# Start and ends of stages in a two-block transformer kernel: router sigmoid, low parts, warm products, projection order, LoRA operations

## The chip, the cores and the metric

The kernel runs on the 8 cores of one Trainium2 chip, one program on all of them and no exchange between them. Core c works on batch c // 2; both cores of a pair compute all 256 rows of their batch, and only the last attention and the last LoRA stage are done for the core's own 128 rows, which it writes. The time is the device time in microseconds (us) of the slowest core. Engines: PE is TensorE (matrix products), DVE is VectorE, ACT is ScalarE, POOL is GpSimd, SP issues the DMAs.

## The reference

x has shape (4, 256, 256), float32. Six blocks run one after the other, each on the layer norm of x:

```
x = x + 0.5 * moe(LN(x))        # 16 experts of 176 and a shared part of 352
x = x + rope_attention(LN(x))   # 16 heads of 16, rotary, causal
x = x + 0.5 * moe(LN(x))
x = x + 0.5 * lora(LN(x))       # x W^T + 8 LoRA experts of rank 16, top 2
x = x + masked_attention(LN(x)) # 16 query, 8 key heads, landmark mask
x = x + 0.5 * lora(LN(x))
```

The expert block: scores = sigmoid(x gate^T); the two best of four groups and then the four best experts are kept; their weights are scaled to sum 1. y = sum over experts of (silu(x W1^T) * (x W3^T) * weight) W2^T, plus a shared part without a weight. The LoRA block: probs = softmax(x gate^T), the top two are scaled to sum 1 and multiplied by 16; out = x W^T + sum over experts of weight * (x A_e^T) B_e^T. The mask of the last attention keeps a local window and the tokens with the best score of norm and diversity.

## The kernel before, in words

Each engine has a queue of its own, written out by hand in the order in which it runs; semaphores join them. An instruction that waits holds up everything behind it on its engine. `S["name"]` is a semaphore of a stage, `link(...)` on VectorE is an operation that the next one waits for, `link.free(...)` one that it doesn't.

**Precision.** A float32 product is done as three bfloat16 products: high times high, high times low, low times high. ScalarE casts the high part of a weight chunk (L1498), GpSimd subtracts the low part in three thirds of 128x256 (L1474): two thirds for the products up, the third for the product down. For chunk 1 (`BY_VECTOR`) VectorE casts (L1516) and subtracts the two thirds (L1520), and GpSimd its last third, placed behind chunk 0's. Chunk 12's low part is VectorE's alone. The high and low parts of both expert blocks are made in the first and kept in SBUF for the second. SP loads the 25 chunks of 384 KB into 10 buffers, so chunk c + 10 is loaded when chunk c is split.

**First expert stage** (`moe_vector`, `moe_scalar`, `moe_tensor` with `moe[0]`). VectorE takes statistics of x, GpSimd the root (L284), TensorE transposes (L342) and adds 2x into the output bank (L572), ScalarE and VectorE copy the transposes (L523, L394), and VectorE subtracts xT_lo (L399). TensorE then runs `first_up` for chunk 0: its high and low products with xT_hi, the router's logits (L590), and the products with xT_lo. For each chunk c follow `up_high(c + 1)`, `up_low(c)` (L595) and, three to four chunks behind, `down` (L647). ScalarE: high parts of chunks 0 and 2, 3 (`split(range(1, EARLY))` leaves out chunk 1), the sigmoid (L526), the load of silu's table (L527), and then silu (L531), the high part of g (L540) and one or two weight chunks in turn. VectorE runs the router (L454 to L500) with the first gated products (L407, L409) and their low parts (L421) in between. `keep_warm(n)` (L322) issues n products of 128x512 that nobody reads.

**Rotary attention** (`rope_*`, `core_*`). The core works in units of four heads and one tile of queries; tile 0 has one bank of P in a unit, tile 1 two. For each unit: scores (L881) and mask (L888), row maximum (L782), exponentials (L822), transposes of P (L905), their high part on ScalarE (L831) and low part on VectorE (L788), and the weighing with V (L927 to L931). Two units make a half of 128 columns of the output of one tile. `norm` (L796, L799) divides it, TensorE transposes it (L941), ScalarE copies it (L837), and `project` multiplies it with the projection's weights (L949) into `psP[q]`, onto x, which `add_x` has put there (L1118 or L1311). Halves come in the order (0,0), (1,0), (1,1), (0,1) as (tile, half). The second expert stage starts with the statistics of tile 1, then tile 0 (L382 to L387). Transposes of P go to three banks in turn, so from the fourth on they wait for the low part that reads the bank's last content.

**First LoRA stage** (`lora_*`): centring, transposes and logits, the two best logits (L1357), ranks by comparisons (L1366 to L1371), exponentials on ScalarE (L1396, L1399), the weights (L1370 to L1375), hw = hidden times weight (L1378), transposes of hw (L1438) and the product with B (L1441). **Masked attention** (`mark_*`): layer norm (`ln_vector`), GpSimd's root, the scaled ones and the mean (L1153, L1262), keys, values, queries, the mask, and the same core for one tile of queries, four units of two banks. **Last LoRA stage**: the same for one tile; `keep_warm(WARM_GATE)` stands between its products and the transposes of hw.

## Time and profile before

Three runs: 197.62, 197.82, 198.07 us, median 197.82.

| | |
|---|---|
| profiled execution | 198.23 us |
| its span, slowest core (7) | 196.4 us |
| spans of the 8 cores | 194.3 to 196.4 us |
| TensorE busy | 180.9 us, 92% |
| VectorE busy | 134.2 us, 68% |
| ScalarE busy | 108.2 us, 55% |
| GpSimd busy | 64.0 us, 33% |
| chain that ended last | TensorE 69%, VectorE 16%, ScalarE 6% |

All times of the trace are us from the start of a core's span; a row of an engine in order of time has the start, the length (of all its instructions, where it merges several, xN), engine, line, operation, what it writes and reads, and in brackets how long the engine sat idle before it and what ended that. Ends of matmuls are modelled: a product of 256 columns shows 0.27 us and the next starts 0.11 behind it. The chain is followed back from the last instruction.

### The profile page before, as it was taken

To read this page: it belongs to the slowest core of one execution; us is meant where nothing else is said; L and a number is where in the kernel's file an instruction comes from. 1 tells how busy PE (TensorE), PEld (TensorE's weight loads), DVE (VectorE), ACT (ScalarE), POOL (GpSimd) and SP (SyncE) were. 2 spreads that over 40 slices of the span, in tenths; PEclk is the share of its full clock that TensorE was granted. 3 is DMA by queue.
4 is the path that set the end of the run, shared out by engine and by line. 5 is a ranking of instruction groups with operands and counts; after the bars stand their busy time and mean duration, and the time that the engine had idled before them with its cause. 6 is when DMAs were issued, how large, how long until landed. Compare 5 with 4: busy or idle time off the path is not lost.

```text
span 196.4 us, 4258 instructions; the slowest of 8 cores (194.3 to 196.4 us)
## 1 busy us (share of the span) xinstructions
PE 180.9 (92%) x1600; PEld 139.7 (71%) x1600; DVE 134.2 (68%) x369; ACT 108.2 (55%) x252; POOL 64.0 (33%) x96
## 2 busy tenths in 40 slices
PE   7499999999998999898999999999999989899783
PEld 2378888888885455577578888888888747357651
DVE  1576879775858697998558559555557567788661
ACT  2369787676633567998636235333336404579320
POOL 0588999999990106000110000000000105700010
PEclk9789999999999999999999999999999999999998
DMA  5999985899300000000000000000000000000000
GB/s 97 286 305 312 342 246 175 235 237 306 150 0 3 0 0 0 5 0 3 0 5 0 3 0 0 3 0 0 3 2 0 3 0 0 0 0 3 5 0 28
DMA packets 4773, 13.55 MB, mean 69 GB/s; under 512 B 656, under 2 KB 1296, under 8 KB 4624
## 3 DMA queue, kind: packets, MB, share of 16 engines
q1 hardware_dynamic: 4752, 13.27, 23.2%
q8 instruction: 13, 0.21, 0.4%
q14 instruction: 8, 0.07, 0.1%
HBM read 13.14 MB, written 0.13 MB: 68 GB/s over the span
## 4 chain that ended last, share of the span: by engine, by line
PE 69%; DVE 16%; ACT 6%; issue 3%; DMA 2%; POOL 1%; SPq 0%; DVEq 0%; ACTq 0%; POOLq 0%
PE pp L595 31%; PE pp L647 15%; PE pp L322 4%; PE pp L1077 3%; DVE nmax L782 3%; DVE scratch L788 3%; ACT scratch L831 2%; DMA x<-in_x 2%; ACT scratch L822 2%; PE pp L1408 2%; PE pp L949 1%; PE pp L888 1%; PE pp L858 1%; PE pp L905 1%; PE pp L1268 1%
## 5 line engine op out<-in xcount | busy, mean ns | idle before, releaser
L1474 POOL TENSOR_TENSOR w_lo<-scratch,w_hi 128x256 bf16<-128x256 f32 x70 | 49.6, 745 | 2.1 <-DVE w_hi L1516 1.1
L595 PE MATMUL pp<-xT_hi,w_hi 128*128 128x256 bf16 x200 | 49.9, 273 | 0.4 <-DVE QKT L409 0.3
L595 PE MATMUL pp<-xT_lo,w_hi 128*128 128x256 bf16 x200 | 49.5, 272 | 0.0
L595 PE MATMUL pp<-xT_hi,w_lo 128*128 128x256 bf16 x200 | 42.1, 273 | 0.0
L531 ACT ACTIVATE silu<-pp 128x256 f32<-128x256 f32 x50 | 19.0, 381 | 30.7 <-PE pp L595 30.7
L409 DVE TENSOR_TENSOR QKT<-silu,pp 128x256 f32<-128x256 f32 x44 | 18.5, 420 | 21.2 <-ACT silu L531 21.0
L284 POOL TENSOR_TENSOR lnt<-lnt 128x2 f32<-128x2 f32 (+1 forms) x5 | 3.4, 681 | 89.5 <-DVE lnt L298 59.8
L647 PE MATMUL pp<-w_hi,ghi 128*128 128x256 bf16 x100 | 27.2, 272 | 0.5 <-DVE glo L421 0.4
L647 PE MATMUL pp<-w_hi,glo 128*128 128x256 bf16 x100 | 27.2, 272 | 0.0
L647 PE MATMUL pp<-w_lo,ghi 128*128 128x256 bf16 x100 | 27.2, 272 | 0.0
L421 DVE TENSOR_TENSOR glo<-g,ghi 128x256 bf16<-128x256 f32 x50 | 26.2, 524 | 1.3 <-ACT ghi L540 0.9
L540 ACT ACTIVATE ghi<-g 128x256 bf16<-128x256 f32 x50 | 20.6, 413 | 10.7 <-DVE g L414 8.6
L595 PEld LDWEIGHTS pp<-xT_hi,w_hi 128*128 128x128 bf16 x200 | 19.4, 98 | 3.7 <-ACT xT_hi L523 0.6
L414 DVE TENSOR_TENSOR g<-QKT,pp 128x256 f32<-128x256 f32 x44 | 18.2, 414 | 5.1 <-PE pp L671 5.1
L595 PEld LDWEIGHTS pp<-xT_lo,w_hi 128*128 128x128 bf16 x200 | 19.6, 99 | 2.3
L595 PEld LDWEIGHTS pp<-xT_hi,w_lo 128*128 128x128 bf16 x200 | 19.6, 98 | 2.3
L1498 ACT ACTIVATE w_hi<-scratch 128x768 bf16<-128x768 f32 x24 | 20.0, 836 | 1.4 <-DMA scratch<-in_wall 1.3
L822 ACT ACTIVATE scratch<-pp,nmax 128x256 f32<-128x256 f32 (+1 forms) x48 | 17.6, 496 | 2.7 <-DVE nmax L782 2.6
L322 PE MATMUL pp<-w_hi 128*128 128x512 bf16 x62 | 16.5, 379 | 0.0
L782 DVE TENSOR_REDUCE nmax<-pp 128x4 f32<-128x1024 f32 (+1 forms) x12 | 12.4, 1040 | 2.8 <-PE pp L888 2.8
L788 DVE TENSOR_TENSOR scratch<-pp,scratch 128x512 bf16<-128x512 f32 x20 | 13.0, 685 | 0.9 <-ACT scratch L831 0.8
L905 PE MATMUL pp<-cf,scratch 128*128 128x128 f32 x80 | 11.8, 276 | 1.4 <-DVE scratch L788 1.3
(200 smaller groups left out, 291.4 us busy)
## 6 DMA issues: line engine op xcount, KB each, us to landing
scratch<-in_wall SPq DMA_DIRECT2D x25, 384.0 KB, 6.5
wm<-in_wmisc SPq DMA_DIRECT2D x1, 2312.0 KB, 13.8
cf<-in_const_f SPq DMA_DIRECT2D x1, 353.0 KB, 7.1
x<-in_x SPq DMA_DIRECT2D x2, 128.0 KB, 3.0
cb<-in_const_bf SPq DMA_DIRECT2D x1, 224.0 KB, 7.2
out<-x_own SPq DMA_DIRECT2D x1, 128.0 KB, 1.9
cf<-in_const_f SPq DMA_DIRECT2D x1, 72.0 KB, 3.8
gate<-in_gate SPq DMA_DIRECT2D x1, 16.0 KB, 4.2
```

The lines of the kernel that those rows point to most:

```text
L322: nc.tensor.matmul(ps, src[:, 0:P], src[:, P:P + 512], start=True, stop=True)
L409: nc.vector.tensor_tensor(u_s[n % (2 * SLOTS)], silu_s[n % SLOTS], h3(n), ALU.mult).then_inc(S["h_free"], 1)
L421: nc.vector.tensor_tensor(glo_s[s], g_s[n % SLOTS], ghi_s[s], ALU.subtract).then_inc(S["glo"], 1)
L531: nc.scalar.activation(silu_s[n % SLOTS], h1(n), ACT.Silu).then_inc(S["silu"], 1)
L540: nc.scalar.activation(ghi_s[n % G_SLOTS], g_s[n % SLOTS], ACT.Copy).then_inc(S["ghi"], 1)
L595: return nc.tensor.matmul((h1(c), h3(c))[m], w[:, at], xs[:, k * SEQ:(k + 1) * SEQ], start=first, stop=last, skip_group_check=(c == 0 or S ...
L647: mm = nc.tensor.matmul(psY[q], tile(g[s], q, P), w[:, at], start=False, stop=(c == CH - 1 and n == 2), skip_group_check=True)
L782: nc.vector.tensor_reduce(m, src.rearrange("p a (c k) -> p a c k", c=2), axis=AX, op=ALU.max, negate=True).then_inc(S["nmax"], 1)
L788: nc.vector.tensor_tensor(PT_lo[m % 4], psPT[m % 3], PT_hi[m % 4], ALU.subtract).then_inc(S["PT_lo"], 1)
L822: e = nc.scalar.activation(Pr[q][:, (2 * a + c) * nk:(2 * a + c + 1) * nk], psS[q][:, a * 512 + c * nk:a * 512 + (c + 1) * nk], ACT.Exp, b ...
L1474: nc.gpsimd.tensor_tensor(w_lo[:, at], tile(w_stage[c % STAGES], m), w_hi[:, at], ALU.subtract).then_inc(w_lo_done, 1)
L1498: nc.scalar.activation(w_hi[:, c * CW:(c + 1) * CW], w_stage[c % STAGES], ACT.Copy).then_inc(w_hi_done, 1)
```

## The change

- `moe_vector`: VectorE subtracts both xT_lo ahead of `split_high` (the cast of chunk 1), not behind it.
- `moe_scalar`: in the first expert stage the high part of chunk 3 is moved behind the sigmoid and the load of silu's table.
- `moe_tensor`: `WARM_FIRST` is 2 instead of 4, the two `WARM_CHUNK` products are gone, and for chunk 1 `up_low(1)` comes ahead of `up_high(2)`.
- The core: in the masked attention the last bank of P goes to `bank[3]` and waits for no low part. In the rotary attention `add_x` for tile 1 comes ahead of the weighing of the unit before. The projection is issued in halves of one tile: all those of the tile that isn't last, then the last tile's.
- `mark_vector`: variance plus epsilon ahead of both centrings.
- `lora_vector`: the reduction of the ranks ahead of the wait for ScalarE; the sum is scaled by 1/16 in the addition; the multiplication of the exponentials by 16 and the reciprocal is gone, and hw is multiplied by the reciprocal as a column in the same operation.

```diff
-WARM_CHUNK, WARM_WEIGH, WARM_GATE, WARM_FIRST, WARM_UNIT = 2, 2, 6, 4, 1
+WARM_GATE, WARM_FIRST, WARM_UNIT = 6, 2, 1
...
-            split_high()
             for k in range(KT):
                 dve.wait_ge(S["xhi"], k + 1)
                 dve.wait_ge(S["xtf"], KT)
                 nc.vector.tensor_tensor(tile(xT_lo, k, SEQ), tile(xTf, k, SEQ), tile(xT_hi, k, SEQ),
                                         ALU.subtract).then_inc(S["xlo"], 1)
+            split_high()
             split_low()
...
-            split(range(1, EARLY))
+            split(range(1, EARLY - 1))
             act.wait_ge(S["logits"], 1)
             nc.scalar.activation(score[:, :], psG[:, 0:NT * E], ACT.Sigmoid).then_inc(S["score"], 1)
             nc.scalar.preload_act_table(ACT.Silu)
+            split(range(EARLY - 1, EARLY))
...
-                    if c == 0:
-                        keep_warm(WARM_CHUNK, bank[4])
+                    if c == BY_VECTOR:
+                        up_low(c)
                     if c + 1 < CH:
                         up_high(c + 1)
-                    if c:
+                    if c and c != BY_VECTOR:
                         up_low(c)
...
+            def ps_pt(self, m):
+
+                return bank[3] if self.qtiles == 1 and m == self.before[-1] - 1 else psPT[m % 3]
...
-                    if m >= 3:
+                    if m >= 3 and C.ps_pt(m) is psPT[m % 3]:
                         pe.wait_ge(S["PT_lo"], m - 2)
-                    else:
+                    elif m < 3:
                         taken((0, 2, 3)[m])
...
                 transpose_P(j)
+                if len(C.finish) > 2 and j == units - 2:
+                    pe.wait_ge(S["P"], j + 1)
+                    add_x(C.order[0])
                 if j:
                     weigh(j - 1)
             n, last = len(C.finish), units - 1
-            if n > 2:
-                pe.wait_ge(S["P"], last)
-                add_x(C.order[0])
...
             weigh(last)
+            pe.wait_ge(S["yTs"], n - 1)
+            for half in C.halves[:-1]:
+                if half[0] != C.last_tile:
+                    project(half)
             if n > 2:
-                project(0, C.finish[0])
-            transpose_y(n - 1, C.finish[n - 1])
-            project(n - 2, C.finish[n - 2])
-            project(n - 1, C.finish[n - 1])
+                transpose_y(n - 1, C.finish[n - 1])
+            for half in C.halves[:-1]:
+                if half[0] == C.last_tile:
+                    project(half)
+            if n == 2:
+                transpose_y(n - 1, C.finish[n - 1])
+            pe.wait_ge(S["yTs"], n)
+            project(C.halves[-1])
...
-            ln_vector(dve, S, [tile(x, q) for q in range(NT)], ready, normalise=False)
+            ln_vector(dve, S, [tile(x, q) for q in range(NT)], ready, normalise=False, root_first=True)
...
+            link.free(nc.vector.tensor_reduce(te(lrank), both.rearrange("p t e s j -> p t e (s j)"), axis=AX, op=ALU.add))
             dve.wait_ge(S["exp"], n)
-            link.free(nc.vector.tensor_scalar(total, second, 1.0, None, ALU.add))
-            link(nc.vector.tensor_reduce(te(lrank), both.rearrange("p t e s j -> p t e (s j)"), axis=AX, op=ALU.add))
+            link(nc.vector.tensor_scalar(total, second, 1.0, 1.0 / LORA_ALPHA, ALU.add, ALU.mult))
+            dve.wait_ge(S["exp"], 2 * n)
+            link.free(nc.vector.scalar_tensor_tensor(wn, lrank, 2.0, lexp, ALU.is_lt, ALU.mult))
             link(nc.vector.reciprocal(total, total))
-            dve.wait_ge(S["exp"], 2 * n)
-            link(nc.vector.scalar_tensor_tensor(te(wts), te(lexp), LORA_ALPHA, spread(total), ALU.mult, ALU.mult))
-            link(nc.vector.scalar_tensor_tensor(wn, lrank, 2.0, wts, ALU.is_lt, ALU.mult))
             dve.wait_ge(S["hidden"], 1)
             for q in range(n):
-                nc.vector.tensor_tensor(tile(hw, q, P).rearrange("p (e r) -> p e r", r=LR),
-                                        tile(psHid, q, P).rearrange("p (e r) -> p e r", r=LR),
-                                        tile(wn, q, LE).unsqueeze(2).broadcast_to([P, LE, LR]), ALU.mult).then_inc(S["hw"], 1)
+                nc.vector.scalar_tensor_tensor(tile(hw, q, P).rearrange("p (e r) -> p e r", r=LR),
+                                               tile(psHid, q, P).rearrange("p (e r) -> p e r", r=LR), total[:, q:q + 1],
+                                               tile(wn, q, LE).unsqueeze(2).broadcast_to([P, LE, LR]),
+                                               ALU.mult, ALU.mult).then_inc(S["hw"], 1)
```

## Rows read from the trace of the kernel before

**Rows 1.** Cores: span from first to last instruction, mean granted TensorE clock.
```profile
core 7: 196.4 us, clock 0.988
...
core 5: 195.0 us, clock 1.000
```

**Rows 2.** Stretch of core 7: length, busy us by engine, granted clock, DMA.
```profile
9.00:10.00 1.00, 1.00 (x4) 0.82 (x4) 0.85 (x3) 0.43 (x2) 0.31 (x1) 0.50 0.97 320
```

**Rows 3.** Chain that ended last, 20 to 21 us: start, length, what.
```profile
20.39 0.79 DVE glo L421
```

**Rows 4.** VectorE in order of time, core 7, 9 to 12 us.
```profile
9.82 0.55 DVE L1516 CAST w_hi<-scratch 128x768 bf16<-128x768 f32 x1
10.29 1.23 DVE L399 TENSOR_TENSOR xT_lo<-xTf,xT_hi 128x256 bf16<-128x256 f32 x2
```

**Rows 5.** ScalarE in order of time, core 7, 13 to 15 us.
```profile
13.54 0.20 ACT L526 ACTIVATE score<-pp 128x32 f32<-128x32 f32 x1 [1.10 <-PE pp L590]
13.76 1.28 ACT L527 ACT_TABLE_LOAD   x1
```

**Rows 6.** GpSimd in order of time, core 7, 10 to 66 us.
```profile
10.45 5.18 POOL L1474 TENSOR_TENSOR w_lo<-scratch,w_hi 128x256 bf16<-128x256 f32 x7 [1.14 <-DVE w_hi L1516]
16.25 42.44 POOL L1474 TENSOR_TENSOR w_lo<-scratch,w_hi 128x256 bf16<-128x256 f32 x60 [0.62 <-ACT w_hi L1498]
```

**Rows 7.** TensorE in order of time, core 7, expert stage.
```profile
7.56 0.44 PE L342 MATMUL pp<-cf,xn 128*128 128x128 f32 x1 [2.34 <-DVE xn L260]
...
13.79 0.59 PE L322 MATMUL pp<-w_hi 128*128 128x512 bf16 x2
...
58.85 0.60 PE L595 MATMUL pp<-xT_hi,w_lo 128*128 128x256 bf16 x4
```

**Rows 8.** Core 5, first expert stage: ScalarE, VectorE, GpSimd, TensorE.
```profile
10.17 0.84 ACT L1498 ACTIVATE w_hi<-scratch 128x768 bf16<-128x768 f32 x1 [1.54 <-DMA scratch<-in_wall]
11.88 0.85 ACT L1498 ACTIVATE w_hi<-scratch 128x768 bf16<-128x768 f32 x1 [0.86 <-DMA scratch<-in_wall]
12.63 0.18 ACT L526 ACTIVATE score<-pp 128x32 f32<-128x32 f32 x1
...
8.80 1.07 DVE L1516 CAST w_hi<-scratch 128x768 bf16<-128x768 f32 x1
...
8.15 49.84 POOL L1474 TENSOR_TENSOR w_lo<-scratch,w_hi 128x256 bf16<-128x256 f32 x70 [2.52 <-ACT w_hi L1498]
...
57.54 0.60 PE L595 MATMUL pp<-xT_hi,w_lo 128*128 128x256 bf16 x4
```

**Rows 9.** TensorE, core 7, end of the rotary attention.
```profile
92.11 0.68 PE L1118 MATMUL pp<-x,cf 128*128 128x256 f32 x2
92.63 0.60 PE L905 MATMUL pp<-cf,scratch 128*128 128x128 f32 x4
...
95.02 1.11 PE L949 MATMUL pp<-wm,YT 128*128 128x256 f32 x4
```

**Rows 10.** VectorE, core 7, end of the rotary attention.
```profile
93.95 0.69 DVE L788 TENSOR_TENSOR scratch<-pp,scratch 128x512 bf16<-128x512 f32 x1 [0.53 <-ACT scratch L831]
...
96.71 0.43 DVE L382 BATCH_NORM_STATS2 stats<-pp 128x6 f32<-128x256 f32 x1 [0.98 <-PE pp L949]
```

**Rows 11.** VectorE, core 7, first LoRA stage.
```profile
157.29 0.17 DVE L1374 SCALAR_TENSOR_TENSOR lsmall<-lsmall 128x16 f32<-128x16 f32 x1
...
157.71 0.49 DVE L1378 TENSOR_TENSOR hw<-pp,lsmall 128x128 f32<-128x128 f32 x2
```

**Rows 12.** VectorE, core 7, layer norm of the masked attention.
```profile
161.42 0.35 DVE L262 TENSOR_SCALAR xn<-x,mv 128x256 f32<-128x256 f32 x1
161.68 0.16 DVE L250 TENSOR_SCALAR lnt<-mv 128x2 f32<-128x2 f32 x1
```

**Rows 13.** TensorE, core 7, end of the masked attention and last stage.
```profile
182.34 0.66 PE L905 MATMUL pp<-cf,scratch 128*128 128x128 f32 x4 [0.56 <-DVE scratch L788]
...
190.90 1.46 PE L322 MATMUL pp<-w_hi 128*128 128x512 bf16 x6
```

More of the change, by code:

```diff
@@ L787, in PT_low @@
                     dve.wait_ge(S["PT_hi"], m + 1)
-                    nc.vector.tensor_tensor(PT_lo[m % 4], psPT[m % 3], PT_hi[m % 4], ALU.subtract).then_inc(S["PT_lo"], 1)
+                    nc.vector.tensor_tensor(PT_lo[m % 4], C.ps_pt(m), PT_hi[m % 4], ALU.subtract).then_inc(S["PT_lo"], 1)
             def norm(i):
@@ L830, in PT_high @@
                     act.wait_ge(S["PT"], m + 1)
-                    nc.scalar.activation(PT_hi[m % 4], psPT[m % 3], ACT.Copy).then_inc(S["PT_hi"], 1)
+                    nc.scalar.activation(PT_hi[m % 4], C.ps_pt(m), ACT.Copy).then_inc(S["PT_hi"], 1)
             def take_yT(n, halves):
@@ L904, in transpose_P @@
                         at = (k * 4 + c) * P
-                        mm = nc.tensor.transpose(psPT[m % 3][:, c * P:(c + 1) * P], Pr[j % 2][:, at:at + P], ident)
+                        mm = nc.tensor.transpose(C.ps_pt(m)[:, c * P:(c + 1) * P], Pr[j % 2][:, at:at + P], ident)
                     mm.then_inc(S["PT"], 1)
@@ L942, in transpose_y, with project @@
                 mm.then_inc(S["yT"], 1)
-            def project(n, halves):
-                pe.wait_ge(S["yTs"], n + 1)
-                for q, hh in halves:
-                    last = [h for h in C.halves if h[0] == q][-1] == (q, hh)
-                    mm = nc.tensor.matmul(C.psP[q], tile(YT, T * hh + q, P), wp[:, hh], start=False, stop=last,
-                                          skip_group_check=True)
-                    if last:
-                        mm.then_inc(S["proj"], 1)
+            def project(half):
+                q, hh = half
+                last = [h for h in C.halves if h[0] == q][-1] == half
+                mm = nc.tensor.matmul(C.psP[q], tile(YT, T * hh + q, P), wp[:, hh], start=False, stop=last,
+                                      skip_group_check=True)
+                if last:
+                    mm.then_inc(S["proj"], 1)
             lead(qkT, scores)
@@ L1349, in lora_vector @@
             link.free(nc.vector.tensor_scalar(half_root[:, 0:n], rstd[:, 0:n], 0.5, None, ALU.mult))
-            lexp, lrank, wts, wn, top, lg = (lsmall[:, k * NT * LE:k * NT * LE + n * LE] for k in range(6))
+            lexp, lrank, _, wn, top, lg = (lsmall[:, k * NT * LE:k * NT * LE + n * LE] for k in range(6))
             most, total, second = (lsmall[:, 6 * NT * LE + k * NT:6 * NT * LE + k * NT + n] for k in range(3))
             te = lambda a: a.rearrange("p (t e) -> p t e", e=LE)
-            spread = lambda c: c.unsqueeze(2).broadcast_to([P, n, LE])
             dve.wait_ge(S["logits"], 1)
```

## The prediction

> **What bounds the kernel now.** I read the cores first, because the time is that of the slowest: core 7, at 196.4 us, was 1.4 us behind core 5 [rows 1]. The stretches say why. Its TensorE stood idle for 2.34 us before its first transposes [rows 7] and then had a granted clock of 0.50, the 1.2 GHz level, until about 11 us [rows 2]. Then I read the chain of waits. It is TensorE for most of the span, above all in the two expert stages, and short VectorE and ScalarE pieces elsewhere. Inside an expert stage a product is 0.11 us behind the next and nothing on TensorE is removed there. What can move is where a stage starts and ends. Last I read the four engines in order of time around each edit, and for the first expert stage how far ahead GpSimd is of TensorE.
>
> That last view decides most. GpSimd makes the low halves of the weights. From 16.25 us it runs 60 operations without a pause to 58.69 [rows 6], 0.71 us each, whatever TensorE does. The middle third of the last chunk is done one operation (0.63) before the end, at 58.06, and TensorE reads it at 58.85 [rows 7]: 0.8 us ahead. In core 5 GpSimd ends at 57.99, so that third is done at 57.36 and read at 57.54 [rows 8]: 0.18 us ahead, and some 0.06 of this is the semaphore. TensorE cannot gain more in this stage than that, however early it starts, unless GpSimd gains too.
>
> **First expert stage, what gets faster.** Four warm products go. Six take 1.46 us with the 0.38 of the last one's drain [rows 13], so 0.216 each: two ahead of the first chunk (0.43) and two behind it (0.43, the stretch at 13.79 in [rows 7]). The low parts of x no longer wait for the cast of chunk 1 (0.55 in core 7 [rows 4], 1.07 beside GpSimd in core 5 [rows 8]). The sigmoid no longer waits for the high part of chunk 3: in core 5 that ran from 11.88 and the sigmoid started at 12.63 on its heels; it could have followed chunk 2, which ended at 11.01 [rows 8]. So there the sigmoid comes at 10.95, the table load (1.28 [rows 5]) ends at 12.4, chunk 3 follows it (0.75 to the next start) and the first silu starts 0.95 us earlier. In core 7 the sigmoid waited for its logits (13.54, 1.10 idle [rows 5]), so it gains only the 0.43; chunk 3, done in that idle time before, now stands between table load and silu and costs 0.3 more than the gain. By the second silu, which before waited for the products of chunk 1 (now 1.3 us earlier), core 7 is 0.2 ahead. That silu feeds the VectorE chain that ends in the low part of g at 20.39 [rows 3], and that chain, not TensorE, starts the second down product: minus 0.2 in core 7, minus 0.95 in core 5, if nothing else binds.
>
> **First expert stage, what gets later.** GpSimd waits at two places. Its third of chunk 1 needs VectorE's cast, now behind both subtractions. In core 7 these start at 9.95 (no GpSimd beside them: 0.34 apart), the cast ends at 11.2 instead of 10.37: 0.8 later. Its chunk 3 needs ScalarE's high part. The seven operations from 10.45 [rows 6] put chunk 3 at 13.7. In the new order it is: logits 13.11, sigmoid 0.2, table 1.28 to 14.61, high part 0.84, so 15.5. Three operations of 0.65 give 17.45 for chunk 4 against 16.25: GpSimd is 1.2 late, 0.75 of that was its lead, and the stage ends 0.45 later. In core 5 the cast ends near 11.1 (0.8 later), about half of which comes back because fewer operations overlap it, and chunk 3's high part (13.3) is then in time: 0.4 late against a lead of 0.1, so 0.3 later. The bounds: below, GpSimd does not bind and the stage gains 0.95; above, both waits add, 0.8 and 1.8, less nothing, 2.6 late. I take plus 0.45, the sum for the core that set the time. The tail after the last chunk (silu, g, low part, down) is a chain from that chunk's products and moves with it.
>
> The Trainium skill, "SBUF — State Buffer" (section "SBUF: two separate sides"), says that VectorE, in an operation with two SBUF inputs, and GpSimd take the shared port pair as an exclusive lock, for the whole instruction. Row and rule meet in the 1.23 us of the two subtractions against 0.85 that they take elsewhere. By the rule the moved subtractions cost GpSimd what they did before, only earlier; its sum would be the late start alone, which is the 0.8 without the half that I gave back: plus 0.7 in core 5, the upper side of my range there.
>
> **Rotary attention, its end.** Adding x for tile 1 (92.11 to 92.63 [rows 9]) moves ahead of a weighing that waits for VectorE anyway (0.25 idle). The last transposes then start at 92.11, not 92.63. ScalarE copied them with 0.9 idle ahead, VectorE's last low part had 0.53 idle [rows 10]: it starts at 93.45, right behind its predecessor, and the last weighing ends 0.5 earlier. Then the projection. Before, TensorE from 95.02 projects tile halves (0,0) and (1,0), transposes, and projects (1,1) [rows 9]; statistics of tile 1 start at 96.71 after 0.98 idle [rows 10]. Now (1,0) and (1,1) come first, four products of 0.215 and 0.38 of drain: from 94.52 to 95.59. Statistics start 1.12 earlier. Tile 0 then has its last half at 96.84 against VectorE's 96.74, so 0.1 is lost: 1.0 remains. ScalarE reloads its table (1.28) ahead of the copy of x; that copy lands at 97.73 and TensorE needs 98.68, so it hides, with 0.5 to spare after one added product. Bounds 0.5 (only the first part) and 1.12. I take minus 1.0.
>
> **First LoRA.** One operation between reduction and hw goes (0.21 from one start to the next, 157.29 [rows 11]), the reciprocal runs beside its neighbour (0.08) and the sum's scaling is folded in. The reduction ahead of ScalarE's exponentials costs nothing: these end at 157.04, about when it is needed. hw now multiplies twice, by a column and a broadcast; no row has that form: as fast as now (0.49 for two [rows 11]) or 0.07 to 0.13 slower; I take 0.04. Minus 0.25 (0.1 to 0.33), all on the path, since TensorE was idle ahead of the transposes. **Last LoRA:** the same operations go, but six warm products run from 190.90 and end at 192.20 [rows 13], when hw had been done for 0.2. They stay. Zero; without them it would be another 0.25.
>
> **Masked attention.** Variance plus epsilon comes ahead of the centring, 161.42 instead of 161.68 [rows 12]; GpSimd's root, the scaled ones and the mean follow: minus 0.27. The transposes of x wait 0.07 longer, under that. At the end the last bank of P goes into its own bank, so its transposes no longer wait for a low part (182.34, 0.56 idle [rows 13]). They run 0.7 earlier; behind them VectorE's last low part had 0.24 idle, and it gives 0.3. The earlier projection of the first half gains nothing: before, it ran while ScalarE copied the second half. Minus 0.3 (0 to 0.4).
>
> **Sum.** The profiled execution took 198.23, its span 196.4 and 1.83 around it. 198.23 + 0.45 - 1.0 - 0.25 - 0.27 - 0.3 = 196.86, which is 1.37 less. That execution stood 0.41 above the median of the runs, so against 197.82: **196.45**. For core 5 the sum is minus 1.5. Second expert stage: its order is unchanged and it moves whole.
>
> **Rivals.** (1) GpSimd does not bind, because its operations overlap VectorE less: 60 take 42.44 where 0.63 each would be 37.8, so 4.6 of it is overlap and a fifth would do. For it: none of its waits fell in that stretch; against: nothing in the change spaces them out. Core 7 gets its 0.2, the others 0.95: 195.1 to 195.8, say 195.4. (2) The stage ends give half: the table load or the bank's readers are late next, rotary 0.5 and mask 0.27 alone: 0.45 - 0.77, so 197.5. (3) Slower: GpSimd is late by both waits, 2.6 us, in a core with 0.1 of lead. 2.5 - 1.82 is plus 0.7: 198.5. It decides from 2.3 on, that is chunk 3 starting after 16 us in core 5; it would need a transfer of chunk 3 some 2 us behind the 11.88 of [rows 8]. (4) The warm products held the clock. Core 7 shows that an idle stretch brings 0.50 [rows 2, 7]. If it falls for 3 us after the products are gone, 3 us of products take 6; 1 us of idle takes some: 196.45 + 2 = 198.5. Against it: no new idle stretch is over 1 us, and such ones stand at 1.00 now. The Trainium skill, "TensorE: Matmul & The Clock Gate" (section "Part 1: The HAM clock gate"), says that the slow clock is the default and activity releases it; the rule speaks for this rival. (5) The sigmoid is not on any path and nothing is gained or lost: 197.8.
>
> **Chances.** Forecast 0.53 (its own range 195.9 to 196.9), (1) 0.20, (2) 0.12, (3) 0.07, (4) 0.05, (5) 0.03. A change under 0.2% (0.4 us) can't be told from none. Faster: the forecast, (1) and half of (2), 0.79, and a little of the rest, 0.80; same 0.10; slower 0.10. The range 195.2 to 197.5 leaves out (3), (4), (5) and the lower edge of (1), under 0.2.
>
> **What would show it.** GpSimd's 60 operations start at 16.2 to 17.4, and TensorE has waits for w_lo where it had none, about chunk 11 and at chunk 24; if those are absent, (1). Statistics of tile 1 start 2.1 us behind the start of the last low part of P, not 2.8. hw to the transposes: 0.25 shorter between the logits and them. The last stage keeps its length. If the clock of other cores than a late one is under 1.00 before 20 us, (4). The forecast is wrong if the first expert stage ends over 0.5 us earlier or over 1 us later, counted from the first transposes.

## The result, and the profile of the changed kernel

The changed kernel takes **196.99 us** (median of 7 runs, 196.63 to 197.33) against 197.82 for the kernel before (7 runs): a ratio of 0.9958, 95% interval 0.9942 to 0.9974. It is 0.83 us faster; 1.37 were forecast. The time lies inside the stated range (195.2 to 197.5), but above the 195.9 to 196.9 that the forecast gave its own mechanism. The profiled execution took 197.33 with a span of 195.3. In what follows, run times are medians of all executions, while ratios, their intervals and the counts of cores leave out executions in which one die ran slower as a whole at a lower clock.

The cores of the changed kernel, to be held against [rows 1]:

```profile
core 1: 195.2 us, clock 0.982
...
core 4: 192.7 us, clock 1.000
...
core 7: 195.3 us, clock 0.982
```

Only core 7 stood at 0.99 or less before. Now cores 0, 1, 5, 6 and 7 do. Cores 1 and 7 stand at 0.982: they lose clock at the start, as core 7 did [rows 2], and once more later.

From its page: the chain that ended last by engine and the top of it by line, and one group of instructions (busy time, mean ns of one | idle time before it and what ended it).

```profile
PE 52%; POOL 23%; DVE 11%; ACT 8%; issue 2%; DMA 2%; SPq 0%; ACTq 0%; DVEq 0%; POOLq 0%
POOL w_lo L1483 22%; PE pp L596 17%; PE pp L648 9%; PE pp L322 6%; DVE scratch L793 4%; PE pp L1088 3%; DVE nmax L787 3%; ACT scratch L836 2%; PE pp L1417 2%; ACT scratch L827 2%; DMA x<-in_x 2%; PE pp L952 1%; PE pp L893 1%; PE pp L573 1%;
...
L596 PE MATMUL pp<-xT_hi,w_lo 128*128 128x256 bf16 x200 | 42.1, 273 | 0.2 <-POOL w_lo L1483 0.2
```

The chain now runs through GpSimd's low halves for 22% of the span, most of the first expert stage, though TensorE waited for them for very little. Two rows of the chain in core 7 (start, length, what) and then GpSimd and TensorE in order of time show why:

```profile
54.71 4.15 POOL w_lo L1483 x6
58.86 0.05 issue
```

```profile
11.20 3.07 POOL L1483 TENSOR_TENSOR w_lo<-scratch,w_hi 128x256 bf16<-128x256 f32 x4 [0.83 <-DVE w_hi L1525]
15.16 44.32 POOL L1483 TENSOR_TENSOR w_lo<-scratch,w_hi 128x256 bf16<-128x256 f32 x63 [0.89 <-ACT w_hi L1507]
...
58.90 0.61 PE L596 MATMUL pp<-xT_hi,w_lo 128*128 128x256 bf16 x4 [0.24 <-POOL w_lo L1483]
```

GpSimd starts its last 63 operations at 15.16 and never pauses. TensorE reads the last chunk's middle third at 58.90, 0.05 after GpSimd finished it. Before, it read it at 58.85 [rows 7], 0.97 after GpSimd finished it at 57.88. The other seven cores show 0.05 or 0.06, where they had 0.16 to 0.18.

ScalarE and VectorE of core 7 at the start, against [rows 4, 5]:

```profile
12.73 0.20 ACT L526 ACTIVATE score<-pp 128x32 f32<-128x32 f32 x1 [1.91 <-PE pp L591]
12.94 1.28 ACT L527 ACT_TABLE_LOAD   x1
14.24 0.84 ACT L1507 ACTIVATE w_hi<-scratch 128x768 bf16<-128x768 f32 x1
...
9.42 1.23 DVE L398 TENSOR_TENSOR xT_lo<-xTf,xT_hi 128x256 bf16<-128x256 f32 x2
10.57 0.55 DVE L1525 CAST w_hi<-scratch 128x768 bf16<-128x768 f32 x1
```

End of the rotary attention, core 7, against [rows 9, 10]: TensorE projects the two halves of tile 1 (four products) and then those of tile 0, VectorE's statistics wait 0.45 instead of 0.98, and ScalarE's copy follows its table load directly.

```profile
94.55 1.13 PE L952 MATMUL pp<-wm,YT 128*128 128x256 f32 x4
95.52 0.27 PE L946 MATMUL pp<-cf,Y 128*128 128x128 f32 x1
95.63 1.23 PE L952 MATMUL pp<-wm,YT 128*128 128x256 f32 x4
...
95.72 0.43 DVE L382 BATCH_NORM_STATS2 stats<-pp 128x6 f32<-128x256 f32 x1 [0.45 <-PE pp L952]
...
96.12 1.28 ACT L510 ACT_TABLE_LOAD   x1
97.42 0.39 ACT L517 ACTIVATE x<-pp 128x256 f32<-128x256 f32 x1
```

First LoRA stage and the layer norm behind it, VectorE of core 7, against [rows 11, 12]:

```profile
156.18 0.18 DVE L1382 SCALAR_TENSOR_TENSOR lsmall<-lsmall 128x16 f32<-128x16 f32 x1
156.27 0.16 DVE L1383 RECIPROCAL lsmall<-lsmall 128x2 f32<-128x2 f32 x1
156.46 0.61 DVE L1386 SCALAR_TENSOR_TENSOR hw<-pp,lsmall 128x128 f32<-128x128 f32 x2
...
160.22 0.17 DVE L250 TENSOR_SCALAR lnt<-mv 128x2 f32<-128x2 f32 x1
160.29 0.61 DVE L262 TENSOR_SCALAR xn<-x,mv 128x256 f32<-128x256 f32 x2
```

End of the masked attention. Stretches of core 7 (length, busy us by engine, granted clock, DMA), then TensorE there in order of time, and the same products in core 4, whose clock did not fall:

```profile
184.00:185.00 1.00, 0.63 (x3) 0.39 (x3) 0.00 (x0) 0.28 (x1) 0.00 (x0) 0.95 0.00 0
185.00:188.00 3.00, 3.00 (x9) 1.20 (x8) 1.51 (x6) 0.66 (x2) 0.58 (x1) 0.50 0.00 0
188.00:189.00 1.00, 1.00 (x8) 1.00 (x9) 0.28 (x3) 0.00 (x0) 0.00 (x0) 0.84 0.00 0
```

```profile
184.46 0.83 PE L952 MATMUL pp<-wm,YT 128*128 128x256 f32 x2 [0.37 <-ACT YT L842]
185.08 1.91 PE L322 MATMUL pp<-w_hi 128*128 128x512 bf16 x4
...
182.65 0.70 PE L952 MATMUL pp<-wm,YT 128*128 128x256 f32 x2 [0.37 <-ACT YT L842]
183.41 0.81 PE L322 MATMUL pp<-w_hi 128*128 128x512 bf16 x3
```

For over 3 us core 7 runs at 0.50, the 1.2 GHz level. The kernel before has 1.00 there in every core. Core 7 entered this stage 1.80 us behind core 4 (scaled ones at 161.23 and 159.43). Its last statistics are 1.94 behind (185.33, 183.39) and its last hw 2.60 (190.34, 187.74). The fall costs it **0.80 us**. Over all 17 cores in which the profiles of this document show such a fall, the stretch from the scaled ones to the last x is 0.78 to 0.94 longer than in a core without one.

The balance by stage, from the starts of VectorE's operations in core 7, before and after:

| stretch | before | after | moved | forecast |
|---|---|---|---|---|
| end of first expert stage (statistics) | 62.91 | 62.96 | +0.05 | +0.45 |
| the same, median of eight cores | 61.49 | 61.78 | +0.29 | +0.3 (core 5) |
| from there to tile 1's statistics | 33.80 | 32.76 | -1.04 | -1.0 |
| second expert stage, to its end | 53.89 | 53.93 | +0.04 | 0 |
| its end to hw, and hw to x | 7.11 + 1.85 | 6.81 + 1.91 | -0.24 | -0.25 |
| x to the scaled ones | 3.13 | 2.86 | -0.27 | -0.27 |
| scaled ones to last statistics, core 4 | 24.29 | 23.96 | -0.33 | -0.3 |
| the same, core 7 | 24.31 | 24.10 | -0.21 | -0.3 |
| last statistics to last x, core 4 | 6.65 | 6.66 | 0 | 0 |
| the same, core 7 | 6.66 | 7.32 | +0.66 | 0 |

From the end of the first expert stage to the last x, core 4 shows -1.78, and the forecast's four terms sum to -1.82. In core 7 it is -1.06, because of the fall. (The time around the span went from 1.83 to 2.03, the stretch from the last x to the span's end from 2.79 to 2.64: together nearly nothing.)

### The profile page after: what moved, and what is told of

It reads as the page before. It is cut to its first block, busy times and chain, and to the rows that moved or that the text cites. A ratio compares the mean times of both kernels' runs of the same rounds, so it can differ in the third digit from the quotient of the medians.

```text
span 195.3 us, 4246 instructions; the slowest of 8 cores (192.7 to 195.3 us)
## 1 busy us (share of the span) xinstructions
PE 181.5 (93%) x1596; PEld 139.8 (72%) x1596; DVE 133.3 (68%) x367; ACT 107.7 (55%) x252; POOL 64.0 (33%) x96
## 2 busy tenths in 40 slices
DMA packets 4772, 13.54 MB, mean 69 GB/s; under 512 B 656, under 2 KB 1296, under 8 KB 4624
## 4 chain that ended last, share of the span: by engine, by line
PE 52%; POOL 23%; DVE 11%; ACT 8%; issue 2%; DMA 2%; SPq 0%; ACTq 0%; DVEq 0%; POOLq 0%
POOL w_lo L1483 22%; PE pp L596 17%; PE pp L648 9%; PE pp L322 6%; DVE scratch L793 4%; PE pp L1088 3%; DVE nmax L787 3%; ACT scratch L836 2%; PE pp L1417 2%; ACT scratch L827 2%; DMA x<-in_x 2%; PE pp L952 1%; PE pp L893 1%; PE pp L573 1%; PE pp L342 1%
## 5 line engine op out<-in xcount | busy, mean ns | idle before, releaser
L322 PE MATMUL pp<-w_hi 128*128 128x512 bf16 x60 | 17.0, 400 | 0.0
```

Source lines behind the costliest of these rows:

```text
L322: nc.tensor.matmul(ps, src[:, 0:P], src[:, P:P + 512], start=True, stop=True)
```

## The experiments

Two questions: what do the edits of the first expert stage cost, and what brings the clock down at the masked attention's end? Each diff is against the changed kernel, unless it says otherwise; ratios are to the kernel before, run on the same chip in turn with them. Experiments 1 to 4 share one chip, 5 to 8 a second and 9 to 12 a third. The last two gave the kernel before 199.2 and 199.6 us (197.9 on the first), so times of different chips are not compared. Ratios are a weak bridge too, because the kernel before is itself more often slowed on the last two chips: the fourth column of the table at the end has it at a lowered clock in 17 of 192 cores on the first chip, 25 of 104 on the second and 31 of 104 on the third. The changed kernel ran only in its own comparison with the kernel before, not beside any experiment. What carries the argument is therefore the length of a stage in cores whose clock did not fall, and the number of cores in which it fell.

**1. All edits of the first expert stage undone.**
```
-WARM_GATE, WARM_FIRST, WARM_UNIT = 6, 2, 1
+WARM_CHUNK, WARM_GATE, WARM_FIRST, WARM_UNIT = 2, 6, 4, 1
...  split_high() ahead of both subtractions; split(range(1, EARLY)) ahead of the sigmoid;
...  two warm products behind chunk 0; up_low(1) behind up_high(2)
```


> All edits of the first expert stage are undone (the cast of chunk 1 ahead of xT_lo, chunk 3's high part ahead of the sigmoid, four warm products back, up_low(1) behind up_high(2)); every other edit stays. Theory G (GpSimd's low halves bound the end of that stage, and the edits start them later): TensorE reads the last chunk's low half some 0.3 us earlier than in the changed kernel, GpSimd's last 60 operations start at 15.5 in the median core instead of 16.0, and the time is 0.2 to 0.5 under the changed kernel, 196.5 to 196.8. Rival P (TensorE and VectorE bound that stage, GpSimd is hidden): these edits save what the early sigmoid saves, so undoing them costs 0.5 to 0.9, 197.5 to 197.9.

Measured: 196.16 us, ratio 0.991 (0.9882 to 0.9937). Its interval just misses the changed kernel's (0.9942 to 0.9974), from another comparison. GpSimd and TensorE of core 7:

```profile
13.82 44.32 POOL L1482 TENSOR_TENSOR w_lo<-scratch,w_hi 128x256 bf16<-128x256 f32 x63
...
57.68 0.60 PE L595 MATMUL pp<-xT_hi,w_lo 128*128 128x256 bf16 x4
```

The 63 operations still take 44.32 us, as in the changed kernel, and TensorE no longer stands waiting. The earlier start of this core is mostly not the edit: its x came at 3.47 and its clock did not fall at the start, where the changed kernel's core 7 had 5.03 and a fall. In the median core GpSimd starts its last 60 operations at 15.70 for 16.03, TensorE reads the last chunk 0.04 earlier, not 0.3, and the stage ends at 61.73 for 61.78. From GpSimd's first operation to the stage's end the median core takes 53.45 us here and 53.63 in the kernel before, and 53.75 to 53.85 in the changed kernel, experiment 2, 3, 5, 6 and 7, which have the new start. So the new start costs 0.1 to 0.4 us, and the first stage's edits do not pay; the 0.8 us in time is not explained by them.

**2. The first stage's edits alone**, on the kernel before.


> The kernel before with the edits of the first expert stage alone. Theory G: first low parts to the end of that stage not shorter; statistics at its end 0.1 to 0.4 later, time 0.1 to 0.4 over before, so 197.9 to 198.2. Rival P: 0.5 to 0.9 under before, 196.9 to 197.3.

Measured: 198.03 us, ratio 1.0003 (0.9986 to 1.002). Nothing is gained. TensorE's row of core 7 has the changed kernel's wait, with the rest as before:

```profile
59.10 0.61 PE L596 MATMUL pp<-xT_hi,w_lo 128*128 128x256 bf16 x4 [0.23 <-POOL w_lo L1475]
```

The sigmoid started 1.4 us earlier in the median core (11.20 for 12.60 before), the first down product 0.7 earlier, and the stage ended 0.4 later (61.87 for 61.49), 0.16 of which is GpSimd's later first operation.

**3. Mask's end undone: the bank and the tile-by-tile projection.**
```
-                return bank[3] if self.qtiles == 1 and m == self.before[-1] - 1 else psPT[m % 3]
+                return psPT[m % 3]
...  for the last of two output tiles, transpose_y ahead of both projections
```


> The changed kernel with the last bank of P again in the three banks in turn, and the first half's projection of the masked attention again behind the transposes of the second; the rest stays. Theory C (these two edits shift TensorE's idle stretch at the end of the masked attention so that its granted clock falls to 0.5 in many cores, which costs 0.6 to 0.9 us there): the number of cores with a clock of 0.99 or less falls to that of the kernel before, the edits' own gain of 0.3 is lost, and the time is 0.3 to 0.5 under the changed kernel, 196.5 to 196.7. Rival M (the clock falls by where in the chip's own rhythm a core happens to be, not by these edits): as many cores at 0.99 or less as in the changed kernel and 0.3 over it, 197.3.

Measured: 196.67 us, ratio 0.9942 (0.992 to 0.9964). Undisturbed cores lose 0.55 us of span against the changed kernel (193.90, 193.35), yet the time is no worse: no core's clock falls at the mask's end. Of the 0.55, 0.33 is the masked attention: scaled ones to last statistics take 24.30 us for 23.97. The rest came earlier, since this execution's cores ended the first expert stage later (62.15 for 61.78) by the same instructions.

**4. GpSimd makes the down third of a chunk one chunk late**, so that each chunk's up thirds come 0.7 us sooner.
```
+            lows = [(by_pool[0], 0), (by_pool[0], 1)]
+            for n, c in enumerate(by_pool[1:]):
+                lows += [(c, 0), (c, 1), (by_pool[n], 2)] + ([(BY_VECTOR, 2)] if n == 0 else [])
```


> The changed kernel; GpSimd does the third for the down product of a chunk behind the two thirds for the up products of its next chunk, with the same 70 operations. Theory G: the last chunk's up thirds are done 0.63 us earlier and the stage ends 0.5 to 0.6 earlier, until the VectorE chain binds (0.6 to 0.9 to be had): time 0.4 to 0.6 under the changed kernel, 196.4 to 196.6. Rival P: no change, 197.0.

Measured: 196.45 us, ratio 0.9937 (0.9914 to 0.996). GpSimd ended at 59.04 in the median core, not 58.29, because it now needs chunk 2's high part one operation earlier. So the up thirds of the last chunk came at about 57.6 and TensorE read them at 57.66: still on its heels. Of the 0.7 us, 0.06 were had in the median core's end (61.72 for 61.78). The time came out where the expectation had it, but not by its mechanism, which accounts for 0.06 of the 0.54 us.

**5. Only the bank undone**, the projection kept.
```
-                return bank[3] if self.qtiles == 1 and m == self.before[-1] - 1 else psPT[m % 3]
+                return psPT[m % 3]
```


> The changed kernel with only the last bank of P back among the three in turn. Before, 0.7 of the 8 cores had a clock of 0.99 or less in an execution; in the changed kernel 3.1; with both edits at the mask's end undone 0.5. Theory C1 (the early last transposes take products out of the idle stretch, and the clock falls behind it): under 1 core in an execution, time near the run with both undone, 0.3 under the changed kernel. Theory C2 (the projection of the first half, taken out of the wait for the second, does it): still 3 cores, time 0.2 to 0.3 over the changed kernel because the 0.3 of the bank is lost.

Measured: 196.63 us, ratio 0.9894 (0.9845 to 0.9943). The clock stays up, and scaled ones to last statistics take 24.30 us, as in experiment 3. Core 5 of this kernel and of experiment 1, which has the bank, in the same stretches:

```profile
182.00:184.00 2.00, 1.54 (x15) 0.92 (x13) 0.50 (x2) 0.28 (x1) 0.00 (x0) 1.00 0.00 0
184.00:186.00 2.00, 1.60 (x9) 0.56 (x6) 1.16 (x4) 0.48 (x2) 0.38 (x1) 1.00 0.00 0
```

```profile
182.00:184.00 2.00, 1.54 (x5) 0.66 (x6) 0.50 (x2) 0.28 (x1) 0.00 (x0) 0.92 0.00 0
184.00:186.00 2.00, 2.00 (x7) 0.92 (x6) 1.16 (x4) 0.38 (x1) 0.44 (x1) 0.50 0.00 0
```

**6. Only the mask's projection undone**, the bank kept.
```
+            if n == 2:
+                transpose_y(n - 1, C.finish[n - 1])
...  (ahead of both projections, and gone from between them)
```


> The changed kernel with only the projection of the masked attention's first half back behind the transposes of the second. Theory C1: still about 3 cores of 8 at 0.99 or less, time as the changed kernel. Theory C2: under 1 core, and as the bank's 0.3 is kept, 0.5 to 0.6 under the changed kernel, 196.4.

Measured: 197.02 us, ratio 0.9909 (0.9882 to 0.9937), with the most cores at a lowered clock of all: 52 of 88, against 3 of 40 in experiment 5. Its undisturbed cores take 23.97 from scaled ones to last statistics. With experiment 5 this settles which edit it is: the bank brings both the falls and the whole 0.33 us, and the projection neither.

**7. Three warm products in the waits of the mask's end**, one ahead of the last weighing and one on either side of the last transpose of Y.
```
+            if n == 2:
+                keep_warm(1)
...
+                keep_warm(1)
...
+                keep_warm(1)
```


> The changed kernel with three warm products (0.22 each) in waits at the end of the masked attention: ahead of the last weighing, ahead of and behind the last transposes of y. Theory C (the clock falls because TensorE does too little there): under 1 core of 8 at 0.99 or less; the products lie in waits, so they cost 0 to 0.1; time 0.4 to 0.7 under the changed kernel, 196.3 to 196.6. Rival M (chip's rhythm alone): 3 cores still, time 0 to 0.2 over the changed kernel.

Measured: 196.10 us, ratio 0.9871 (0.9816 to 0.9926), the lowest time on its chip, 0.92 below experiment 6, though the intervals overlap. TensorE of core 7:

```profile
182.59 0.38 PE L322 MATMUL pp<-w_hi 128*128 128x512 bf16 x1
182.85 0.33 PE L946 MATMUL pp<-cf,Y 128*128 128x128 f32 x1
183.02 0.38 PE L322 MATMUL pp<-w_hi 128*128 128x512 bf16 x1
183.55 0.70 PE L952 MATMUL pp<-wm,YT 128*128 128x256 f32 x2 [0.15 <-ACT YT L842]
```

The fill takes up 0.22 of the 0.37 us that TensorE waited, and the projection does not start later: scaled ones to last statistics take 23.97 us, 23.96 in the changed kernel's undisturbed cores. No core falls there. Nor does one in the profile of experiment 8, which has the bank and no fill; the fill's effect is read from all profiles together, below.

**8. Only chunk 3's high part back ahead of the sigmoid.**
```
-            split(range(1, EARLY - 1))
+            split(range(1, EARLY))
...
-            split(range(EARLY - 1, EARLY))
```


> The changed kernel with only the high part of chunk 3 back ahead of the sigmoid. Undoing all four edits of the first stage took 0.8 off. Theory G1 (GpSimd's wait for chunk 3 is what it loses): GpSimd's last 60 operations start 0.3 to 0.5 earlier, time 0.3 to 0.6 under the changed kernel. Theory G2 (the late cast of chunk 1 is): 0 to 0.3 over the changed kernel, because the sigmoid comes later too.

Measured: 196.59 us, ratio 0.9884 (0.9834 to 0.9935). GpSimd's last 60 operations start 0.2 us earlier in the median core (15.83 for 16.03), not 0.3 to 0.5.

**9. Only the cast of chunk 1 back ahead of the subtractions.**
```
+            split_high()
             for k in range(KT):
...
-            split_high()
             split_low()
```


> The changed kernel with only VectorE's cast of chunk 1 back ahead of the two subtractions for xT_lo. Theory G2 (the late cast is a part of what GpSimd loses): its last 60 operations start 0.2 to 0.4 earlier, time 0.2 to 0.4 under the changed kernel. Theory G1 (chunk 3's late high part alone): they start where they do in the changed kernel (16.0) and the time stays within 0.2 of it.

Measured: 197.63 us, ratio 0.9889 (0.9851 to 0.9928). GpSimd of core 7 in experiment 8 and then in 9:

```profile
7.73 2.10 POOL L1482 TENSOR_TENSOR w_lo<-scratch,w_hi 128x256 bf16<-128x256 f32 x3 [2.73 <-ACT w_hi L1506]
10.67 47.32 POOL L1482 TENSOR_TENSOR w_lo<-scratch,w_hi 128x256 bf16<-128x256 f32 x67 [0.83 <-DVE w_hi L1524]
```

```profile
7.91 49.79 POOL L1483 TENSOR_TENSOR w_lo<-scratch,w_hi 128x256 bf16<-128x256 f32 x70 [2.67 <-ACT w_hi L1507]
```

The cast is the wait of 0.83 us after three operations: with it back, GpSimd of core 7 runs all 70 without a pause. From its first operation to the start of its last 60 it takes 7.42 us in the median core of experiment 9, 7.84 in 8, 8.03 in the changed kernel, 7.59 before and 7.42 in experiment 1, which has both in their old places. So the cast's place costs GpSimd 0.4 to 0.6 us in the median core, and chunk 3's place 0 (with the cast ahead) to 0.2. Two cores of experiment 9 wait longer: cores 1 and 4 take 8.98 and 8.70. Whether either place is worth anything in time, these two ratios (whose intervals overlap all others of their chips) don't tell.

**10 to 12. Three kernels put together.** All have the fill of experiment 7 and late thirds from chunk 3 on (not yet for chunk 2, the fault of experiment 4). 10 has the old first stage, 11 the new one, and 12 is 10 with
```
-WARM_CHUNK, WARM_GATE, WARM_FIRST, WARM_UNIT = 2, 6, 4, 1
+WARM_CHUNK, WARM_GATE, WARM_FIRST, WARM_UNIT = 2, 4, 4, 1
```


> All four edits of the first stage undone, GpSimd's down thirds one chunk late from chunk 3 on, three warm products at the mask's end; the rest of the change stays. Theory: undoing the first stage gives 0.8, the late thirds let TensorE read the last chunk 0.5 us earlier (VectorE's chain binds then), the warm products take the clock falls away, 0.5: 1.5 to 1.8 under the changed kernel, ratio to the kernel before 0.983 to 0.988. Rival: the gains are one and the same (all three shift the slowest core only), and the ratio stays at the 0.991 of the undone first stage.

> The same with the edits of the first stage kept. Theory G: GpSimd still binds, late by its two waits, but 0.63 us less: statistics at the stage's end 0.2 to 0.4 later than with those edits undone, unless the earlier router then shows: with GpSimd out of the way the VectorE chain is 0.9 earlier in most cores, and this version is faster by up to 0.3. Time within 0.4 of the other version.

> The version with the old start, with four warm products instead of six between the last LoRA's products and the transposes of hw. Theory H (these six, not the LoRA operations, ended that wait): hw to transposes shorter by 0.43, another 0.3 to 0.43 off. Rival W (they hold the clock up): the clock falls in the last stage, and the time is 0 to 0.5 longer.

Measured: 197.23, 196.66 and 197.43 us, ratios 0.9892 (0.9854 to 0.993), 0.9841 (0.978 to 0.9903) and 0.9895 (0.9834 to 0.9955). The intervals overlap, so they are not ranked. Experiment 10 lies between its theory (0.983 to 0.988) and its rival (0.991). With late thirds the new start is no longer behind the old one: the stage ends at 61.53 in the median core of 11, at 62.26 in 10 and 61.92 in 12, and from TensorE's first transposes it takes 55.07, 55.32 and 55.61. That is what one expects if GpSimd was what held the new start back, but single profiles differ by as much. Two readings are firm. First, the four products: VectorE's last hw and TensorE around it, core 7 of 12.

```profile
188.12 1.03 PE L329 MATMUL pp<-w_hi 128*128 128x512 bf16 x4
188.98 0.31 PE L1457 MATMUL pp<-cf,hw 128*128 128x128 f32 x1
...
188.56 0.35 DVE L1396 SCALAR_TENSOR_TENSOR hw<-pp,lsmall 128x128 f32<-128x128 f32 x1
```

The transposes start 0.42 behind the start of hw, where with six they start 0.86 behind it. The last stage is 6.26 us instead of 6.66 in the median core, and no core's clock falls in it. Second, a clock that no edit explains: cores 2 and 3 of kernel 10, side by side, had 0.81 from 18.6 to 33.7 us, among TensorE's densest work, and ended that stage at 63.67 and 63.53 us, the others at 61.19 to 62.61. Cores 6 and 7 of experiments 5, 7 and 9 had the same 0.81 from about 19 to 22.7 us. One stretch of core 2 in kernel 10:

```profile
20.00:24.00 4.00, 4.00 (x33) 3.37 (x31) 2.89 (x8) 3.12 (x7) 4.00 (x7) 0.81 1.01 353
```

| kernel | us | ratio | cores at a clock of 0.991 or less | median span of the other cores | cores whose clock fell at the mask's end (profile) |
|---|---|---|---|---|---|
| before, with 1 to 4 | 197.91 | 1 | 17 of 192 | 195.10 | 0 |
| changed | 196.99 | 0.9958 | 22 of 56 | 193.35 | 5 |
| 1 first stage undone | 196.16 | 0.9910 | 18 of 48 | 193.25 | 5 |
| 2 first stage alone | 198.03 | 1.0003 | 8 of 96 | 195.35 | 0 |
| 3 mask's end undone | 196.67 | 0.9942 | 4 of 64 | 193.90 | 0 |
| 4 late thirds | 196.45 | 0.9937 | 33 of 96 | 193.20 | 2 |
| before, with 5 to 8 | 199.20 | 1 | 25 of 104 | 195.50 | |
| 5 bank undone | 196.63 | 0.9894 | 3 of 40 | 193.90 | 0 |
| 6 projection undone | 197.02 | 0.9909 | 52 of 88 | 193.60 | 3 |
| 7 waits filled | 196.10 | 0.9871 | 3 of 40 | 193.60 | 0 |
| 8 chunk 3 ahead | 196.59 | 0.9884 | 15 of 40 | 193.50 | 0 |
| before, with 9 to 12 | 199.61 | 1 | 31 of 104 | 195.20 | |
| 9 cast ahead | 197.63 | 0.9889 | 29 of 56 | 193.10 | 2 |
| 10 old start, filled | 197.23 | 0.9892 | 30 of 88 | 193.40 | 0 |
| 11 new start, filled | 196.66 | 0.9841 | 3 of 32 | 193.10 | 0 |
| 12 as 10, four warm | 197.43 | 0.9895 | 18 of 40 | 193.10 | 0 |

The fourth column counts cores over all executions compared and takes in losses at the start; the last one counts the eight cores of one profile. The filled kernels 10 and 12 have 30 of 88 and 18 of 40 in it, on the chip where the kernel before has 31 of 104; their profiles show those losses only before 34 us. By the last column the bank with unfilled waits has 17 of 48 cores fallen, kernels without the bank 0 of 32, and with the bank and the fill 0 of 32.

## Why the prediction was right, and where it was wrong

**Right: GpSimd binds the first expert stage.** On this step the first stage hung, and rival (1) fell with it. GpSimd's last 60 operations started at 17.05 in core 7 (17.45 forecast, 16.25 before), they took 42.43 again [rows 6], and the wait for w_lo at chunk 24 appeared, 0.24 us in every core. The one about chunk 11 appeared in four cores (0.55 us near 32.5), not in core 7. Experiment 2 shows that a faster start of TensorE gives nothing alone, experiment 1 that undoing it takes nothing away.

**Its size: near, with luck.** In the median core +0.29 stands against the +0.3 that I had for core 5, but that agreement is worth little: in experiment 1, with the kernel before's first stage, the median core is at +0.24 as well. Counted from GpSimd's first operation the changed kernel's median core is 0.12 later. In core 7 it is +0.05, not +0.45, and the step that missed is the start of the chain to chunk 3's high part. (The lead in core 7 was 0.97, not 0.8, since GpSimd's last operation there took 0.85 us and not 0.63. It took 0.67 in the changed kernel, so the last chunk's middle third came 0.97 later though the 60 operations started 0.80 later, and this cancels the larger lead.) The sigmoid moved from 13.54 to 12.73, 0.81, where I had 0.43 for two warm products. Of the 0.81, 0.59 came before any edit acts: x was 0.17 earlier, and VectorE's two normalizations took 0.73 us, where they had 1.16 in the kernel before with GpSimd already at work beside them. TensorE began its products of x and the identity at 8.32 for 8.91. What the edit gave is the rest, 0.22: at the 1.2 GHz level the two products left took 0.83 us from the first start to the next work, and the four before 1.06, since their later ones ran at 1.00. So the warm products are worth half of what I put in for a core with a fallen clock. Without the 0.59, chunk 3 and with it GpSimd would have come later. By my estimate from these rows the stage would then have ended about 0.6 later than it did, above my 0.45; no run shows it. The cast ended at 11.12 (11.2 forecast). The first down product came 1.25 us earlier in core 7, where I had 0.2; that cost the sum nothing, since GpSimd binds behind it.

In core 5 the two subtractions took 1.56 beside GpSimd and the cast behind them 0.55, not 1.07 [rows 8]. From GpSimd's first operation, its last 60 started 0.61 later than before (8.03 for 7.42), and the last chunk's middle third was done 0.41 later: half of the cast's 0.8 came back, as forecast. The Trainium skill, "SBUF — State Buffer" (section "SBUF: two separate sides"), gives VectorE and GpSimd an exclusive lock on the shared ports; by it the sum was plus 0.7 in core 5. That core ended the stage 0.46 later (61.60, 62.06), 0.17 of which is GpSimd's later first operation (8.15, 8.32): 0.29, and the measurement decides for the smaller value.

**Right: rotary, LoRA, layer norm.** -1.04, -0.24 and -0.27 for -1.0, -0.25 and -0.27. ScalarE's reload and copy ran as worked out (the copy ended at 97.81, 97.73 forecast), but TensorE read the copy at 97.86, so it hid with next to nothing to spare, not 0.5. Inside the LoRA term, hw went from 0.49 to 0.61 for its two operations, 0.12 more and not my 0.04, and the logits to hw gave 0.30. The last LoRA stage is unchanged, and the cover that I named for it is real: with four warm products instead of six it is 0.40 shorter (experiment 12), more than the 0.25 that I had named.

**Half right: the masked attention's end.** Its length without the clock is -0.33 for -0.3, and the projection adds nothing, as forecast. Scaled ones to last statistics take 24.30 us in the median core of each kernel without the bank (before and experiments 2, 3, 5), and 23.96 to 23.98 in every core of the ten kernels with it whose clock did not fall there.

**Wrong: the clock.** This is what is missing from the total. The term that my sum put at nothing is the clock at the masked attention's end. Rival (4) had the mechanism and a price of 2 us, but looked for it where the warm products went, and I gave it little because no new idle stretch is over 1 us. The stage where it fell loses idle time. What the bank edit does there is to move work forward. In core 4 of the kernel before TensorE's last transposes of P start at 181.44 and the addition of x at 181.94, with the last statistics at 186.10. In the changed kernel all eight transposes run at once from 177.92, the addition at 178.79, statistics at 183.39. TensorE of core 4, before and after:

```profile
181.44 0.66 PE L905 MATMUL pp<-cf,scratch 128*128 128x128 f32 x4 [0.56 <-DVE scratch L788]
181.94 0.60 PE L1311 MATMUL pp<-x_own,cf 128*128 128x256 f32 x2
...
177.92 1.04 PE L910 MATMUL pp<-cf,scratch 128*128 128x128 f32 x8
178.79 0.60 PE L1322 MATMUL pp<-x_own,cf 128*128 128x256 f32 x2
```

Behind them TensorE has only products of 16 and 17 columns, two transposes of Y, one projection and the wait of 0.37. That thinner stretch is 0.4 us longer, and in 5 of 8 cores the granted clock goes to 1.2 GHz in it. It costs core 7 0.80 us, where the bank gains 0.33. The Trainium skill, "TensorE: Matmul & The Clock Gate" (section "Part 1: The HAM clock gate"), has the slow clock as the default that activity lifts; the fill of experiment 7, which adds activity and leaves the stage's length at 23.97 us, agrees.

**The sum.** In core 7 the first stage was 0.40 better than forecast, the clock 0.77 worse (+0.45 from the scaled ones to the last x, where core 4 has -0.32), the rest 0.01 better. That is 0.36 short: -1.01 for -1.37 at the last x, and -0.90 in the execution. So the two misses hid half of each other. Rival (2), which had 197.5, would have looked about as near to 196.99; its mechanism is refuted by the stages' own lengths.

**What stays open.** Experiment 1 is 0.8 us under the changed kernel, in a comparison of its own, but its undisturbed cores are only 0.10 shorter. The rest lies in the slowest core. In 3 of the changed kernel's 7 executions a core had 0.982, a loss at the start and one at the mask's end; in none of experiment 1's 6. Whether the new start makes that likelier or six executions are too few, I can't say. Experiment 11 has the new start and, without the fall at the end, the lowest ratio on its chip, though its interval overlaps the others. Why the clock falls in some cores and not in others is open too.

## What to carry to other kernels

In a stage bound by TensorE's products, measure how far ahead the engine is that prepares the operands: when its lead is a fraction of a microsecond, an earlier start of TensorE is worth that fraction, and an edit that delays the helper costs at once. Before taking a wait out of a thin stretch, look at what TensorE is left with between that point and the next dense work, and put a warm product into each wait that remains, since one that fits the wait cost nothing here, while a core whose clock fell lost 0.8 us or more. And when a total comes out short, check it stage by stage in a core that was not disturbed, since two errors of opposite sign can pass for one small one.

## What the runs showed of the hardware

- The granted clock can fall with no wait of TensorE over 0.42 us in the 10 us ahead of it: 0.50 from 185 to 188 us in core 7, behind products of 16 and 17 columns. With three products in the waits it stayed at 1.00 at the mask's end in all eight cores of each of four kernels.
- It falls in some cores of a kernel and not in others that run the same instructions, 17 of 48.
- There is another reduction, to 0.81, in two neighbouring cores while the other six stayed at 1.00, during dense work: 18.6 to 33.7 us in cores 2 and 3 of kernel 10, about 19 to 22.7 us in cores 6 and 7 of experiments 5, 7 and 9.
- GpSimd's operations of 128 x 256 took 0.70 us each in the first stage (63 in 44.32 us in core 7, with the new order and, in experiment 1, with the old).
- An operation with a column and a broadcast as operands took 0.35 us for one 128x128 tile, where the plain product took 0.28 beside it (0.61 and 0.49 for two).
